# A decoder layer on one core: split ahead of rotation, squares in two parts, two heads moved

### What is the reference?

```python
q = h @ wq_comp @ wq_up
q = q.reshape(b, t, H, D).transpose(0, 2, 1, 3)          # H = 16 heads of D = 128
q = _rmsnorm(_apply_partial_rope(q, cos, sin), q_norm_w)  # rotates the first 64 of 128
k = _rmsnorm(_apply_partial_rope(h @ wk, cos, sin), k_norm_w)
...
attn = jnp.einsum('bhts,bsd->bhtd', probs[..., :t], v)
x = attn.transpose(0, 2, 1, 3).reshape(b, t, G, H // G * D)
x = jnp.einsum('btgi,gio->btgo', x, out_w1).reshape(b, t, G * INTER)
return x @ out_w2
```

### What was edited?

DVE's `rotate` is cut in two: keys (`rotate_keys`) stay where they were, queries come after the four `otl` pieces. ACT's `squares` is cut in two and reads the queries in PSUM instead of the rotated ones in SBUF: four heads and the key as soon as they are projected, twelve heads after the rest of the queries is copied out. The exponential of the cross-attention and the copy of `h3s` are put ahead of that. `norms` goes ahead of the router on DVE. On TensorE, each of the four query matmuls signals by itself, heads 12 and 13 of the projection come ahead of the `PX` transposes, head 14 behind them and head 15 behind the cross-attention's output.

```diff
--- before.py
+++ after.py
@@ -416,8 +416,7 @@
             def queries(c):
                 pe.wait_ge(s.hqT, c + 1)
                 for i in range(4):
-                    last = mm(qb[i][0:T, :], hqT[:, :], w_up[:, 512 * i:512 * (i + 1)], start=True, stop=True)
-                last.then_inc(s.q_ps, 1)
+                    mm(qb[i][0:T, :], hqT[:, :], w_up[:, 512 * i:512 * (i + 1)], start=True, stop=True).then_inc(s.q_ps, 1)
 
             def project(b, heads):
 
@@ -536,18 +535,21 @@
                         last = mm(wb[2][0:T, 0:NE], h3s[:, T * k:T * (k + 1)], w_r[:, NE * k:NE * (k + 1)],
                                   start=k == 0, stop=k == KC - 1)
                     last.then_inc(s.lg_ps, 1)
+                if do.A:
+                    project(b, range(12, 14))
                 if do.X:
 
                     pe.wait_ge(s.px_norm, b)
                     if do.Q:
-                        pe.wait_ge(s.q_ssq, b + 2)
+                        pe.wait_ge(s.q_ssq, 2 * (b + 2))
+                        pe.wait_ge(s.q_out, b + 2)
                     for i in range(4):
                         for j in range(QH):
                             h = QH * i + j
                             last = tr(qb[i][0:T, T * j:T * (j + 1)], PX[0:T, T * h:T * (h + 1)], ident[0:T, 0:T])
                         last.then_inc(s.pxT_ps, 1)
                 if do.A:
-                    project(b, range(12, 14))
+                    project(b, range(14, 15))
                 if do.X:
 
                     if do.C:
@@ -563,7 +565,7 @@
                                       skip_group_check=True)
                     last.then_inc(s.oxT_ps, 1)
                 if do.A:
-                    project(b, range(14, 16)).then_inc(s.x1_ps, 1)
+                    project(b, range(15, 16)).then_inc(s.x1_ps, 1)
                 if do.C:
 
                     if do.X:
@@ -744,7 +746,7 @@
 
             def compressed(c):
                 act.wait_ge(s.hq_ps, c + 1)
-                act.wait_ge(s.q_ps, c)
+                act.wait_ge(s.q_ps, 4 * c)
                 copy(hqT[:, :], wb[1][:, 0:T]).then_inc(s.hqT, 1)
                 act.wait_ge(s.kv_ps, c + 1)
                 act.wait_ge(s.v, c)
@@ -757,16 +759,27 @@
                 copy(qr.rearrange("t (h d) -> t h d", d=D)[:, :, RD:D],
                      QS[0:T, :].rearrange("t (h d) -> t h d", d=D)[:, :, RD:D]).then_inc(s.q_out, 1)
 
+            def key_square(c):
+
+                act.wait_ge(s.kv, c + 1)
+                act.wait_ge(s.qk_var, c)
+                fn(junk[:, :], kvs[:, 0:D], ACT.Square, accum_out=ssq[:, NH:NH + 1])
+
+            def squares_first(c):
+
+                act.wait_ge(s.q_ps, 4 * c + 1)
+                act.wait_ge(s.q_rot, c)
+                for h in range(QH):
+                    w = slice(D * h, D * (h + 1))
+                    last = fn(rtmp[:, w], QS[0:T, w], ACT.Square, accum_out=ssq[:, h:h + 1])
+                last.then_inc(s.q_ssq, 1)
+
             def squares(c):
 
                 act.wait_ge(s.q_out, c + 1)
-                act.wait_ge(s.q_rot, c + 1)
-                act.wait_ge(s.k_rot, c + 1)
-                act.wait_ge(s.qk_var, c)
-                fn(junk[:, :], kr[:, :], ACT.Square, accum_out=ssq[:, NH:NH + 1])
-                for h in range(NH):
-
-                    last = fn(QS[0:T, D * h:D * (h + 1)], qr[:, D * h:D * (h + 1)], ACT.Square, accum_out=ssq[:, h:h + 1])
+                for h in range(QH, NH):
+                    w = slice(D * h, D * (h + 1))
+                    last = fn(QS[0:T, w], QS[0:T, w], ACT.Square, accum_out=ssq[:, h:h + 1])
                 last.then_inc(s.q_ssq, 1)
 
             def step(b):
@@ -811,6 +824,8 @@
                        scale=DX ** -0.5).then_inc(s.sx, 1)
                 if do.Q:
                     compressed(b + 1)
+                    key_square(b + 1)
+                    squares_first(b + 1)
                 if do.A:
                     act.wait_ge(s.s_ps, 4 * b + 4)
                     for i in range(4):
@@ -820,17 +835,16 @@
                     for i in range(4):
                         act.wait_ge(s.o_ps, 4 * b + i + 1)
                         copy(oth[:, QW * i:QW * (i + 1)], wb[i][:, 0:QW]).then_inc(s.oT_high, 1)
-                if do.Q:
-                    queries_out(b + 1)
+                if do.X:
+                    act.wait_ge(s.sx_shift, b)
+                    fn(PX[0:T, :], PX[0:T, :], ACT.Exp).then_inc(s.px_exp, 1)
                 if do.C:
                     act.wait_ge(s.h3T_ps, b - 1)
                     act.wait_ge(s.lg_ps, b - 2)
                     act.wait_ge(s.h3_st, 16 * (b - 2))
                     copy(h3s[:, :], wb[1][:, 0:QW]).then_inc(s.h3s, 1)
-                if do.X:
-                    act.wait_ge(s.sx_shift, b)
-                    fn(PX[0:T, :], PX[0:T, :], ACT.Exp).then_inc(s.px_exp, 1)
                 if do.Q:
+                    queries_out(b + 1)
                     squares(b + 1)
                 if do.C:
                     act.wait_ge(s.topd, b - 1)
@@ -851,6 +865,8 @@
             joined(range(0, 12))
             ln1_columns(0)
             compressed(0)
+            key_square(0)
+            squares_first(0)
             queries_out(0)
             squares(0)
             joined(range(12, 16))
@@ -995,10 +1011,8 @@
                 dve.wait_ge(s.h1T_ps, c)
                 ts(h1, row(c), mv[0][:, 0:1], rstd[0][:, 0:1], ALU.subtract, ALU.mult).then_inc(s.ln1_h, 1)
 
-            def rotate(c):
-
-                r3, q3 = (v.rearrange("t (h d) -> t h d", d=D) for v in (qr, QS[0:T, :]))
-                t3 = rtmp.rearrange("t (h d) -> t h d", d=RD)
+            def rotate_keys(c):
+
                 hr = RD // 2
                 dve.wait_ge(s.kv, c + 1)
                 dve.wait_ge(s.kT_ps, c)
@@ -1008,7 +1022,14 @@
                 nc.vector.tensor_copy(kr[:, RD:D], kvs[:, RD:D])
                 dve.wait_ge(s.k_parts, 3 * c + 3)
                 tt(kr[:, 0:RD], kr[:, 0:RD], ktmp[:, :], ALU.add).then_inc(s.k_rot, 1)
-                dve.wait_ge(s.q_ps, c + 1)
+
+            def rotate(c):
+
+                r3, q3 = (v.rearrange("t (h d) -> t h d", d=D) for v in (qr, QS[0:T, :]))
+                t3 = rtmp.rearrange("t (h d) -> t h d", d=RD)
+                hr = RD // 2
+                dve.wait_ge(s.q_ps, 4 * c + 4)
+                dve.wait_ge(s.q_ssq, 2 * c + 1)
                 dve.wait_ge(s.qT_ps, 4 * c)
                 tt(t3[:, :, 0:hr], q3[:, :, hr:RD], s64[:, 0:hr].unsqueeze(1).to_broadcast([T, NH, hr]), ALU.mult)\
                     .then_inc(s.q_parts, 1)
@@ -1020,7 +1041,7 @@
                 tt(r3[:, :, 0:RD], r3[:, :, 0:RD], t3, ALU.add).then_inc(s.q_rot, 1)
 
             def norms(c):
-                dve.wait_ge(s.q_ssq, c + 1)
+                dve.wait_ge(s.q_ssq, 2 * c + 2)
                 dve.wait_ge(s.qk_rstd, c)
                 ts(qkv_var[:, :], ssq[:, :], D * 1e-6, None, ALU.add).then_inc(s.qk_var, 1)
 
@@ -1086,12 +1107,14 @@
                     dve.wait_ge(s.sx_max, b)
                     tt(X3, X3, per_head(mxx[:, :], NX), ALU.subtract).then_inc(s.sx_shift, 1)
                 if do.Q:
-                    rotate(b + 1)
+                    rotate_keys(b + 1)
                 if do.A:
                     for i in range(4):
                         dve.wait_ge(s.oT_high, 4 * b + i + 1)
                         tt(otl[:, QW * i:QW * (i + 1)], wb[i][:, 0:QW], oth[:, QW * i:QW * (i + 1)].bitcast(fp32),
                            ALU.subtract).then_inc(s.oT, 1)
+                if do.Q:
+                    rotate(b + 1)
                 if do.X:
                     dve.wait_ge(s.px_exp, b)
                     red(denx[:, :], X3, AX.X, ALU.add).then_inc(s.px_sum, 1)
@@ -1099,6 +1122,8 @@
                     nc.vector.reciprocal(rx[:, :], denx[:, :]).then_inc(s.px_sum, 1)
                     dve.wait_ge(s.px_sum, 2 * b)
                     tt(X3, X3, per_head(rx[:, :], NX), ALU.mult).then_inc(s.px_norm, 1)
+                if do.Q:
+                    norms(b + 1)
                 if do.C:
 
                     c = b - 2
@@ -1128,8 +1153,6 @@
                     tt(ow3, oh3, per_head(w4[:, :], TOPK, NE), ALU.mult).then_inc(s.ohw, 1)
                     dve.wait_ge(s.ohw, c + 1)
                     red(h3x[:, HID:HXW], ohw[:, :].rearrange("t (k e) -> t e k", e=NE), AX.X, ALU.add).then_inc(s.wd, 1)
-                if do.Q:
-                    norms(b + 1)
                 if do.A:
                     dve.wait_ge(s.x1_ps, b + 1)
                     tt(row(b), row(b), wb[0][0:T, :], ALU.add).then_inc(s.x1, 1)
@@ -1178,6 +1201,7 @@
             ln_stats(0, 0, s.ln1_stats, s.ln1_var)
             ln1_apply(0)
             joined(range(0, 12))
+            rotate_keys(0)
             rotate(0)
             norms(0)
             scale_keys(0)
```

### What did one profiled run look like?

How to read it: one execution, slowest core, us unless ns; L and a number is a source line. 1 busy time by engine, 2 the same in 40 slices (tenths; PEclk the granted TensorE clock), 3 DMA queues, 4 the chain that set the end, 5 groups by cost and what they waited for, 6 DMA issues and landing times. The chain is left out here.

```text
span 1319.4 us, 20922 instructions
## 1 busy us (share of the span) xinstructions
PE 1189.7 (90%) x7761; PEld 933.1 (71%) x7762; DVE 808.2 (61%) x1392; ACT 592.3 (45%) x1402; POOL 351.8 (27%) x279
## 2 busy tenths in 40 slices
PE   7989999899989989989998989479989999999993
PEld 3457567667666756766676667278868999999892
DVE  1154686678678668667867865463226667676661
ACT  1134553454454445345435433241115666666661
POOL 0011102112202211210220121140222666666653
PEclk9888999889899988999989999589998999999997
DMA  7800000000000000000000000620256999999965
GB/s 270 246 36 2 1 9 9 13 8 8 13 10 6 14 13 8 8 13 8 8 14 13 8 9 14 189 81 26 64 217 192 270 293 276 294 274 278 261 132 63
DMA packets 70460, 121.10 MB, mean 92 GB/s; under 512 B 18503, under 2 KB 22135, under 8 KB 70251
## 3 DMA queue, kind: packets, MB, share of 16 engines
q1 hardware_dynamic: 52682, 82.46, 19.2%
q0 software_dynamic: 17728, 37.97, 13.4%
HBM read 93.55 MB, written 28.13 MB: 92 GB/s over the span
## 5 line engine op out<-in xcount | busy, mean ns | idle before, releaser
L1299 POOL TENSOR_TENSOR rall<-qkv_var,phalf 100x17 f32<-100x17 f32 x16 | 49.2, 3074 | 541.4 <-DVE qkv_var L1025 541.4
L375 PE MATMUL QS<-xh,wh 128*128 128x256 f32 x512 | 148.1, 289 | 0.0
L376 PE MATMUL QS<-xl,wh 128*128 128x256 f32 x512 | 145.5, 284 | 0.0
L377 PE MATMUL QS<-xh,wl 128*128 128x256 f32 x512 | 145.4, 284 | 0.0
L1365 POOL DMA_INDIRECT out_rows<-work,idx x64 | 110.6, 1728 | 120.6 <-issue 54.9
L375 PE MATMUL W<-wch,oth 128*100 128x512 f32 x256 | 115.2, 450 | 2.8 <-DVE otl L1093 2.8
L376 PE MATMUL W<-wcl,oth 128*100 128x512 f32 x256 | 111.3, 435 | 0.0
L377 PE MATMUL W<-wch,otl 128*100 128x512 f32 x256 | 109.5, 428 | 0.0
L376 PEld LDWEIGHTS QS<-xl,wh 128*128 128x128 f32 x512 | 99.0, 193 | 1.2
L375 PEld LDWEIGHTS QS<-xh,wh 128*128 128x128 f32 x512 | 98.8, 193 | 1.2
L377 PEld LDWEIGHTS QS<-xh,wl 128*128 128x128 f32 x512 | 98.8, 193 | 0.0
(11 more groups left out here) (204 smaller groups left out, 2882.2 us busy)
## 6 DMA issues: line engine op xcount, KB each, us to landing
raw<-in_w SPq DMA_DIRECT2D x24, 1024.0 KB
raw<-in_w SPq DMA_DIRECT2D x24, 512.0 KB
work<-in_w SPq DMA_DIRECT2D x8, 1024.0 KB
work<-in_w SPq DMA_DIRECT2D x8, 512.0 KB
hx_rows<-h3x SPq DMA_DIRECT2D x16, 212.5 KB
h_columns<-h3s SPq DMA_DIRECT2D x16, 200.0 KB
h3T<-h_columns SPq DMA_DIRECT2D x16, 200.0 KB, 4.7
out_rows<-ytiles POOLq DMA_DIRECT2D x16, 200.0 KB, 2.5
```

The costliest lines, as they stand in the source:

```text
L375: mm(dst, ah, bh, start=start, stop=False)
L376: mm(dst, ah, bl, start=False, stop=False)
L377: return mm(dst, al, bh, start=False, stop=stop)
L1299: return nc.gpsimd.tensor_tensor(out=dst, in0=src, in1=phalf[:, 0:src.shape[1]], op=ALU.pow)
```

### What were the times without the change?

| what | before |
|---|---|
| median of three runs | 1313.39 us |
| the profiled execution, its own time | 1321.14 us |
| its span in the trace | 1319.4 us |
| busy: TensorE, DVE, ACT, GpSimd | 1189.7, 808.2, 592.3, 351.8 us |
| mean granted clock of TensorE | 0.939 |
| idle of GpSimd ahead of `rall`, for `qkv_var` from DVE | 541.4 us |
| in the turn at 500 us, on DVE: rotation of the queries (four operations) | 0.68, 0.68, 1.22, 1.23 us |
| in the same turn, on DVE: rest of the cross-attention softmax | 1.82, 0.25, 1.82 us |
| in the same turn, on ACT: one square of a head, and the read of its sum | 0.27, 0.19 us |

### What was predicted before the run?

TensorE was taken as the bound where the change acts; 3.3 us of wait plus 3.0 us of slow matmuls, 6.3 us in 13 turns, remove about 82 us, giving 1232 us, range 1222 to 1256.

### Faster or slower?

The edit saved 4.9% of the run time.

The changed kernel takes 1248.98 us (median of four runs, 1244.37 to 1252.14), against 1312.05 us of the kernel before in the same comparison: ratio 0.9513, 95% interval 0.9438 to 0.9588. The execution profiled after took 1251.86 us, with a span of 1250.0 us and a mean granted clock of 0.965 (0.939 before).

What follows compares the result with a forecast made beforehand.

Steps and rivals of the forecast that it cites:

- The wait goes, 3.3 us a turn: At TensorE's h3x transposes: splitting ahead of the query rotation on DVE nearly removes the wait for the second otl piece, 3.3 us.
- The low clock follows from the stop and goes with it, 3.0 us a turn: Behind that TensorE stop: six microseconds at half clock hold three of work, so 3.0 us of slow matmuls go per turn.
- The early squares fit into a wait of ACT: On ACT: the squares done early fall into 3.46 us in which it waited for TensorE.
- Rotation and softmax behind the split still come two microseconds ahead of TensorE: On DVE: rotation (3.8 us) and cross-attention softmax (4.1 us) end about 526.4; TensorE needs them at about 528.
- its way to the slow side: Rotation, PSUM squares and softmax over 8 us late; TensorE stops before PX transposes, clock falls: about 1335 us; slower chance 0.02.
- the room: Two microseconds left before TensorE needs the moved work, after twelve heads, the router and two heads moved forward at full clock.
- 1232 us in all: Whole kernel: predicted time 1232 us, range 1222 to 1256; chance of faster by over 1%: 0.95.

### Why was the prediction right, and one of its terms too large?

The main cause: DVE split the attention output behind 3.8 us of query rotation, and TensorE stood still for the second piece, 42.6 us in 13 turns; behind each stop the granted clock was 0.5 for some microseconds. Shown by undoing that order alone in the changed kernel: 1321.95 us instead of 1248.98, with 43.3 us of the same wait and the stretches at 0.50 back.

- *The wait goes, 3.3 us a turn.* Right: TensorE's idle time in 13 turns fell from 44.9 to 1.9 us.
- *The low clock follows from the stop and goes with it, 3.0 us a turn.* The mechanism was right, the size was not, and this is the step that failed. The forecast took six microseconds at half clock from one turn and multiplied them by 13. Over the 13 turns TensorE's busy time fell by 28.2 us, 2.2 us a turn: the mean clock of 0.95 over these turns already said that the low stretches averaged about 47 x 0.05 / 0.5 = 4.7 us a turn, not six, and some of that lies within the stop, where it slows nothing. The turn that was read is one of six with a long low stretch; seven had one about half as long behind a stop of the same length. So 71 us came from these turns, not 82. The Trainium skill, "TensorE: Matmul & The Clock Gate", section "HAM oscillation — how this bites in real kernels", describes a wait in each tile that drops the clock, so that every tile starts cold and the cost of the drop is paid once per tile. This trace agrees, with a stop and a stretch at 0.50 in each of the 13 turns before and a clock of 1.00 over 13 turns after.
- *The early squares fit into a wait of ACT.* Right: that wait went from 3.46 to 1.84 us, and ACT was in time for its copies.
- *Rotation and softmax behind the split still come two microseconds ahead of TensorE.* Right: `PX` (the cross-attention's probabilities) was ready at 517.93 us and needed at 519.98; rotation and softmax took 3.7 and 3.95 us, where the forecast had 3.8 and 4.1. It does not hold for the split first alone: with nothing else changed the kernel took 1302.6 us, as ACT then came late, and TensorE waited 2.68 us for its last square and in 12 of 13 turns lost the clock there. That is the stop ahead of the `PX` transposes that the forecast named as its way to the slow side, ended by ACT's squares. In the changed kernel ACT squares four heads and the key early, and takes the exponential while DVE still splits and rotates. With the two heads back in their old place there was still no stop in the 13 turns and the time was 1241.41 us, so that part, which the forecast counted into the room, was not needed.
- *1232 us in all.* Measured 1248.98, 17 us more, inside the range of 1222 to 1256; two stretches that the forecast did not count nearly cancel. By the two traces: 71.1 us from the 13 turns, 10.1 from what lies ahead of them (7.2 in the turn just ahead, where TensorE had waited 2.7 us for `otl` too, at L375, and the clock had fallen there and at one more stop), and 11.9 lost behind them, together 69.3; between the medians it is 63.1, as the execution profiled before was a long one of its kernel (1321.14 against a median of 1312.05). The 11.9 us lie almost wholly in the experts, whose code is the same: TensorE reached them 211.1 us into that stretch before and 211.7 after. There it waited 10.0 us for gathered rows (`hx_rows`), against 2.7 before. It is not shown that this comes from the change. In single executions, the two kernels with ACT's old order spent 545.0 and 541.3 us behind the turns, the four with the new order 549.3 to 556.9; so a cost of the change there cannot be excluded, and what sets the spread stays open.

### What carries over to other kernels?

Where an engine works through a fixed order, put the short operation that the bounding engine waits for ahead of the long one whose result is needed later; then ask which third engine stood behind the long one, and change its order with it, or the stop only moves. Price a recurring TensorE stop as the stop plus the slow stretch behind it, and take the size of the slow stretch from the mean clock over many turns, not from one turn.

### What did the runs show of the hardware?

- The granted clock fell to 0.50 at each of the 13 stops of 3.1 to 3.6 us in the kernel before. With the split first alone it fell at 12 of 13 stops of about 2.7 us, and stayed at 1.00 at the one that ended at 703.6 us. Stops of 0.8 to 1.3 us, with half of the rotation ahead of the split, left it at 1.00 in all 13 turns.
- Between these lengths there is one stop of 2.43 us, which five of the traces have once, ahead of the key transposes that begin turn 1. The clock fell to 0.50 at it in two of them (the kernel before, and the changed kernel with the heads put back) and stayed at 1.00 in three, so the same stop at the same place can go either way.
- The loss behind a stop varies from turn to turn at an almost equal stop: the 13 stops of the kernel before were at most 3.6 us and 3.3 us on average, and the loss averaged 2.2 us where the turn at 500 us lost about three.
- ACT's square of one head, written to PSUM, takes 0.26 us whether it reads the head from SBUF (the kernel before) or from PSUM (the changed kernel); with the read of its sum, 0.19 us and partly overlapped, one follows the other every 0.29 us. So reading the unrotated queries from PSUM costs nothing.
